# Two-layer sequence block in float32 on one core: frequency halves swapped in every second pair of chunks, border taps of the convolution on four 64x64 quarters of the array

**Trace summary.** The page is one execution under the profiler, slowest core; times in us unless marked ns, Lnnn a source line. Parts: engine busy times, 40 slices in busy tenths (PEclk is TensorE's granted clock), DMA queues, the critical chain, the costliest instruction groups (busy, mean ns, idle before and its releaser), DMA issues. The chain is left out here.

```text
span 6598.5 us, 132201 instructions
## 1 busy us (share of the span) xinstructions
PE 5752.8 (87%) x49916; PEld 3246.0 (49%) x49916; DVE 4530.8 (69%) x7863; ACT 4464.7 (68%) x10040; POOL 74.6 (1%) x151
## 2 busy tenths in 40 slices
PE   7888888888898888898888888898888998888988
PEld 5555544545444555444464555444454445554444
DVE  3777667677667776667747776667776677776676
ACT  2776667776767776767727776767766677767676
POOL 0000000000000000000000000000000000000000
PEclk9999999999999999999999999999999999999999
DMA  3221222211222212222232212222212222112221
GB/s 133 78 57 53 61 70 71 77 52 52 65 65 78 65 52 59 65 71 77 85 89 77 68 49 64 60 71 77 63 48 59 71 71 78 52 53 65 71 71 39
DMA packets 306999, 442.46 MB, mean 67 GB/s; under 512 B 8352, under 2 KB 271008, under 8 KB 271264
## 3 DMA queue, kind: packets, MB, share of 16 engines
q1 hardware_dynamic: 306336, 433.62, 22.7%
HBM read 299.38 MB, written 134.22 MB: 66 GB/s over the span
## 5 line engine op out<-in xcount | busy, mean ns | idle before, releaser
L352 ACT ACTIVATE mid<-pf,cols 128x1024 f32<-128x1024 f32 x1024 | 1119.6, 1106 | 335.8 <-PE pf L807 319.2
L298 ACT ACTIVATE to<-z,vec 128x128 f32<-128x128 f32 x2048 | 816.9, 482 | 762.6 <-DVE z L541 762.6
L298 ACT ACTIVATE to<-z,tap 128x128 f32<-128x128 f32 x2048 | 987.2, 482 | 278.9 <-DVE z L541 278.9
L807 PE MATMUL pf<-xt,w_up 64*128 64x512 f32 x4096 | 1093.3, 628 | 77.1 <-ACT mid L352 77.1
L298 ACT ACTIVATE z<-z,vec 128x128 f32<-128x128 f32 x2048 | 836.4, 482 | 370.8 <-DVE z L541 366.4
L817 PE MATMUL py<-mid,w_down 128*64 128x512 f32 x4096 | 1003.9, 611 | 0.0
L679 PE MATMUL pa<-xa,w_proj 128*128 128x128 f32 x4352 | 978.6, 310 | 16.5 <-issue 10.8
L680 PE MATMUL pa<-xa,w_proj 128*128 128x128 f32 x4352 | 918.3, 296 | 0.0
L664 PE MATMUL pg<-to 128*64 128x65 f32 x4096 | 380.3, 262 | 471.0 <-DVE to L600 469.2
L679 PEld LDWEIGHTS pa<-xa,w_proj 128*128 128x128 f32 x4352 | 741.6, 212 | 82.0 <-issue 41.9
L768 PE MATMUL pf<-to,w_main 128*128 128x512 f32 x1024 | 583.2, 651 | 217.7 <-ACT mid L330 134.7
(11 more groups left out here) (118 smaller groups left out, 7700.8 us busy)
## 6 DMA issues: line engine op xcount, KB each, us to landing
xa<-x_dram SPq DMA_DIRECT2D x68, 1024.0 KB, 6.3
xa<-x_mid_dram SPq DMA_DIRECT2D x68, 1024.0 KB, 6.3
xt<-x_dram SPq DMA_DIRECT2D x64, 1024.0 KB, 6.3
x_mid_dram<-xt SPq DMA_DIRECT2D x64, 1024.0 KB, 5.1
xt<-x_mid_dram SPq DMA_DIRECT2D x64, 1024.0 KB, 6.2
out_dram<-xt SPq DMA_DIRECT2D x64, 1024.0 KB, 5.1
w_proj<-w_proj_dram SPq DMA_DIRECT2D x8, 2072.0 KB, 14.0
w_out<-w_out_dram SPq DMA_DIRECT2D x2, 2048.0 KB, 11.9
```

The costliest lines, as they stand in the source:

```text
L298: last = nc.scalar.activation(dst(i), z[:, s % 2, i, :], ACT.Identity, bias=bias[:, c:c + 1], scale=scale[:, c:c + 1])
L352: nc.scalar.activation(mid[:, u % 4], pf[:, u % 2], ACT.Gelu_apprx_tanh, bias=cols[:, 1 + u % 2:2 + u % 2]).then_inc(mid_done, 1)
L807: last = mm(pf[:, u % 2, par, :], w_up[own, k * P:(k + 1) * P], xt[own, HC * j:HC * (j + 1), 1:T + 1], start=True, stop=True)
```

**Starting point.**

- time, median of 3 runs: 6596.77 us (6589.6 to 6608.86)
- profiled execution, time / span: 6600.35 us / 6598.5 us
- mean granted TensorE clock: 0.942
- PE busy: 5752.8 us (87%)
- DVE busy: 4530.8 us (69%)
- ACT busy: 4464.7 us (68%)
- L768 w_main matmul, x1024: 583.2 us
- L769, L771 w_edge matmuls, x1024 each: 553.8 us each

**Reference program.**

```python
xn = layernorm(x.reshape(b, t, d), ln_attn_g, ln_attn_b)      # d = f * h = 8192
k, v, r = xn @ Wk, xn @ Wv, sigmoid(xn @ Wr)                   # 64 states each
states = scan(s = decay * s + k_t * v_t)                       # over time
x = x + ((r * states) @ Wo).reshape(b, t, f, h)
xn = layernorm(x.reshape(b, t, d), ln_freq_g, ln_freq_b).reshape(b, t, f, h)
# convolution of 3 taps over the 128 frequencies, 64 hidden in and 64 out, zero borders
fo = conv_general_dilated(swapaxes(xn), freq_W, (1,), 'SAME', dimension_numbers=('NCH', 'OIH', 'NCH'))
x = x + gelu(fo + freq_b)
xn = layernorm(x.reshape(b, t, d), ln_time_g, ln_time_b)
to = layernorm(depthwise_causal_conv_over_time(xn, time_W, 3 taps) + time_b, time_ln_g, time_ln_b)
x = x + to.reshape(b, t, f, h)
x = x + (gelu(x @ ffn_W1 + ffn_b1) @ ffn_W2 + ffn_b2)          # 64 -> 256 -> 64 per frequency
```

**Modification.** The host swaps the two frequencies of chunks 2 and 3 in every four chunks, in x, in all weights along the 8192 features, and back in the output. With this order the neighbour that a half of a chunk needs lies on the same or on the other half of the partitions as its target, in all four combinations.

The convolution now works on a whole group of 8 chunks in one call, `conv(it, g)`. Its outputs lie in two PSUM banks, one holds chunks 0, 4, 3, 7 of the group and the other 1, 5, 2, 6. Four full 128x128 matmuls of 256 columns (with the weight matrix of the chunk's kind, straight or swapped) are followed by eight 64x64 matmuls of 256 columns, in two rounds of four, each round using each quarter of the array once. Groups alternate between the old PSUM pair and `py`.

The order of PE's work changes as well. In step s PE issues `attn(s)`, then `gram`, and last `conv(s-1)`, which reads up to the first chunk of group s. For that ACT signals `lead_done` after the first chunk of a group. Weights of the convolution come in one transfer.

```diff
-                        for j in (2 * s - 3, 2 * s - 2):
-                            if 0 <= j < NH:
-
-                                pe.wait_ge(z_used, it * (3 * ZS) + min(HC * (j + 1) // GC + 2, ZS))
-                                if j >= 2:
-                                    pe.wait_ge(fo_done, it * NH + (j - 1))
-                                c = 1 + HC * j
-                                mm(conv_ps[:, j % 2, :], w_main[:, :], to[:, c:c + HC, 1:T + 1], start=True, stop=False)
-                                mm(conv_ps[0:HID, j % 2, :], w_edge[HID:P, :], to[HID:P, c - 1:c + HC - 1, 1:T + 1],
-                                   start=False, stop=True)
-                                mm(conv_ps[HID:P, j % 2, :], w_edge[0:HID, :], to[0:HID, c + 1:c + HC + 1, 1:T + 1],
-                                   start=False, stop=True).then_inc(conv_done, 1)
                         for j in (2 * (s - 2) - 3, 2 * (s - 2) - 2):
                             if 0 <= j < NH:
                                 pe.wait_ge(x2_done, it * NH + (j + 1))
-                                for c in range(HC * j, HC * (j + 1)):
-                                    last = gram(pg, 0, x, c, c == 0, c == CH - 1)
+                                for i in (0, 4, 3, 7) if j % 2 == 0 else (1, 5, 2, 6):
+                                    last = gram(pg, 0, x, GC * (j // 2) + i, j == 0 and i == 0, j == NH - 1 and i == 6)
+                        if 1 <= s <= NG:
+                            conv(it, s - 1)
```

```diff
+                def conv(it, g):
+
+                    if g < NG - 1:
+                        pe.wait_ge(lead_done, it * (NG - 1) + (g + 1))
+                    else:
+                        pe.wait_ge(z_used, it * (3 * ZS) + ZS)
+                    if g >= 2:
+                        pe.wait_ge(fo_done, it * NH + 2 * (g - 1))
+                    bank = [conv_ps[g % 2][:, half, :].rearrange("p (c b t) -> p c b t", b=2, t=T) for half in range(2)]
+                    upper, lower = slice(0, HID), slice(HID, P)
+
+                    def source(i):
+                        c = 1 + GC * g + i
+                        return to[:, c:c + 5:4, 1:T + 1]
+
+                    for kind in range(2):
+                        for half, i in enumerate((3, 2) if kind else (0, 1)):
+                            mm(bank[half][:, kind], conv_w[:, kind, :], source(i), start=kind == 0, stop=False,
+                               skip_group_check=True)
+                    for tap, parts in enumerate([
+                        ((0, upper, 0, upper, -1), (0, lower, 1, upper, 2), (1, upper, 0, lower, 0), (1, lower, 1, lower, 1)),
+                        ((0, upper, 1, upper, 4), (0, lower, 0, upper, 1), (1, upper, 1, lower, 3), (1, lower, 0, lower, 2)),
+                    ]):
+                        for half, outs, kind, ins, i in parts:
+                            last = mm(bank[half][outs, kind], conv_w[ins, 2, tap * HID:(tap + 1) * HID], source(i)[ins],
+                                      start=False, stop=tap == 1, skip_group_check=True)
+                    last.then_inc(conv_done, 1)
```

On ACT the gelu waits for the group's convolution, and the first chunk of a group is signalled:

```diff
+                        if lead is not None and i == 0:
+                            last.then_inc(lead, 1)
...
-                                act.wait_ge(conv_done, it * NH + (j + 1))
+                                act.wait_ge(conv_done, it * NG + (j // 2 + 1))
                                 if j >= 2:
                                     act.wait_ge(x2_done, it * NH + (j - 1))
-                                nc.scalar.activation(fo[:, j % 2, :], conv_ps[:, j % 2, :], ACT.Gelu_apprx_tanh,
-                                                     bias=cols[:, 0:1]).then_inc(fo_done, 1)
+                                nc.scalar.activation(fo[:, j % 2, :], conv_ps[j // 2 % 2][:, j % 2, :],
+                                                     ACT.Gelu_apprx_tanh, bias=cols[:, 0:1]).then_inc(fo_done, 1)
```

More of the change, by code:

```diff
@@ L82, in build @@
         w_down = sb("w_down", [P, 2, HID])
-        w_main = sb("w_main", [P, P])
-        w_edge = sb("w_edge", [P, HID])
+        conv_w = sb("conv_w", [P, 3, P])
         cols = sb("cols", [P, 8])
@@ L112, in build @@
         py = ps("py", [P, 2, 512])
-        attn_ps, conv_ps = pf[:, 0], pf[:, 1]
+        attn_ps, conv_ps = pf[:, 0], [pf[:, 1], py[:, :, :]]
         tap_ps = pf.rearrange("p s a (c t) -> p s (a c) t", t=T)
@@ L145, in build @@
         conv_done = sem("conv_done")
+        lead_done = sem("lead_done")
         fo_done = sem("fo_done")
@@ L154, in build, with by_bank @@
         x4_done = sem("x4_done")
+        def by_bank(x, g, first, half):
+            return x[:, first + GC * g:first + GC * (g + 1), :].rearrange("p (b c) t -> p c b t", c=4)[:, half:4 - half:3 - 2 * half]
         block = ctx.enter_context(nc.Block())
-        N_W_LOADS = 13
+        N_W_LOADS = 8
         N_CONSTS = 15
@@ L224, in _ @@
                     (vec[:, :, :], w["vecs"][:, 0:4]), (vecp[:, 0:W2 + 1], w["vecs"][:, 4:12]), (cols[:, :], w["cols"]),
-                    (w_main[0:HID, 0:HID], w["freq_w"][1]), (w_main[HID:P, HID:P], w["freq_w"][1]),
-                    (w_main[HID:P, 0:HID], w["freq_w"][2]), (w_main[0:HID, HID:P], w["freq_w"][0]),
-                    (w_edge[HID:P, :], w["freq_w"][0]), (w_edge[0:HID, :], w["freq_w"][2]),
+                    (conv_w[:, :, :], w["conv_w"]),
                     (w_up[0:HID, :], w["ffn_w1"]), (w_up[HID:P, :], w["ffn_w1"]),
@@ L290, in halves, with affine @@
                 return [(0, HC, 1), (HC, GC, 2)] if s == 0 else [(0, GC, s + 2)]
-            def affine(dst, it, phase, s, scale, bias, also=None, part=None):
+            def affine(dst, it, phase, s, scale, bias, also=None, part=None, lead=None):
                 for i0, i1, count in halves(s) if part is None else [(*part, s + 2)]:
@@ L323, in tile @@
                         if s < NG:
-                            affine(lambda i: to[:, 1 + GC * s + i, 1:T + 1], it, 0, s, vec[:, G2], vec[:, B2])
+                            affine(lambda i: to[:, 1 + GC * s + i, 1:T + 1], it, 0, s, vec[:, G2], vec[:, B2],
+                                   lead=lead_done if s else None)
                         for j in (2 * s - 3, 2 * s - 2):
                             if 0 <= j < NH:
-                                act.wait_ge(conv_done, it * NH + (j + 1))
+                                act.wait_ge(conv_done, it * NG + (j // 2 + 1))
                                 if j >= 2:
                                     act.wait_ge(x2_done, it * NH + (j - 1))
-                                nc.scalar.activation(fo[:, j % 2, :], conv_ps[:, j % 2, :], ACT.Gelu_apprx_tanh,
-                                                     bias=cols[:, 0:1]).then_inc(fo_done, 1)
+                                nc.scalar.activation(fo[:, j % 2, :], conv_ps[j // 2 % 2][:, j % 2, :],
+                                                     ACT.Gelu_apprx_tanh, bias=cols[:, 0:1]).then_inc(fo_done, 1)
                     for s in range(NG):
@@ L572, in tile @@
                                 dve.wait_ge(fo_done, it * NH + (j + 1))
-                                xh = x[:, HC * j:HC * (j + 1), 1:T + 1]
-                                v.tensor_tensor(xh, xh, fo[:, j % 2].rearrange("p (c t) -> p c t", t=T),
+                                xh = by_bank(x, j // 2, 0, j % 2)[:, :, :, 1:T + 1]
+                                v.tensor_tensor(xh, xh, fo[:, j % 2].rearrange("p (c b t) -> p c b t", b=2, t=T),
                                                 ALU.add).then_inc(x2_done, 1)
@@ L852, in dram, with swap, features_last @@
         return nc.dram_tensor(name, a.shape, F32, kind="ExternalInput").ap()
-    x = np.asarray(inputs["x"]).reshape(BATCH, TPB, T, CH, P)
+    def swap(a, axis):
+        a = np.moveaxis(np.array(a), axis, 0).reshape(CH // 4, 4, 2, HID, -1)
+        a[:, 2:] = a[:, 2:, ::-1].copy()
+        return a
+    def features_last(a):
+        a = np.asarray(a)
+        return np.moveaxis(swap(a, -1).reshape((D,) + a.shape[:-1]), 0, -1)
+    x = features_last(np.asarray(inputs["x"]).reshape(BATCH, TIME, D)).reshape(BATCH, TPB, T, CH, P)
     x_in = dram("x_dram", x.transpose(0, 1, 4, 3, 2).reshape(TILES, P, CH, T))
@@ L862 @@
                                np.ones((D, 1), vecs.dtype)], axis=1)
+        vecs, proj, w_o = features_last(vecs), features_last(proj.T).T, features_last(w["Wo"])
+        taps = w["freq_W"].transpose(2, 1, 0)
+        conv_w = np.stack([np.block([[taps[1], taps[0]], [taps[2], taps[1]]]),
+                           np.block([[taps[1], taps[2]], [taps[0], taps[1]]]),
+                           np.block([[taps[0], taps[2]], [taps[0], taps[2]]])], axis=1)
         zero = np.zeros(P, vecs.dtype)
@@ L869 @@
             "w_out": dram(f"w_out{layer}_dram",
-                          w["Wo"].reshape(STATE, CH // 2, 2, P).transpose(2, 0, 1, 3).reshape(P, CH // 2, P)),
```

(7 more changed lines are left out.)

**Predicted.** The prediction took a serial loop through DVE, ACT and TensorE in the frequency stage as the bound: 320 us more gives 6920 us, plus 70 us for a lower clock, 6990 us, range 6880 to 7200.

**Outcome.** The edit cost 9.3% of the run time.

The changed kernel takes 7211.51 us (median of 4 runs, 7208.51 to 7212.07) against 6601.81 us for the kernel before in the same comparison: ratio 1.0926, 95% interval 1.0909 to 1.0944. That is 610 us more, 19 us for each of the 32 tiles, and above the forecast range of 6880 to 7200 us.

What follows compares the result with a forecast made beforehand.

Steps and rivals of the forecast that it cites:

- Loop of 8.7 us a step at full clock: Frequency stage: DVE, ACT's first chunk, convolution and attention matmuls run in series, 8.7 us a step against 7.05.
- The gain of the convolution itself, about 1.0 us a group: Convolution in the frequency stage: four quarters at once halve the border part, so a group costs about 3.1 us, not 4.1.
- The clock: TensorE in the frequency stage: the 1.2 GHz level doubles its 4.3 us in part of the steps; 70 us, at worst several hundred.
- the 6920 us of the chain: Kernel time with the serial loop, before the clock term: some 10 us more per tile, 320 us over 32 tiles.
- The tail, 2 us won back a tile: End of a tile's frequency stage: the last half group is convolved a step earlier, winning back about 2 us.
- The strongest way to the other side: Frequency stage: DVE's attention wait doesn't follow the convolution, 1.0 us saved per group, about 6340 us; faster by over 0.3%: 0.06.

**Why the direction was right and the size too small.**

**The main cause of the slower time.** The change put the convolution of group s-1 at the end of step s, behind the attention matmuls of step s and in front of those of step s+1, and let it wait for the first chunk of group s. That chunk comes out of the attention output of the same step. The matmuls ran in the order of the program in every timeline here, so a step became a chain of DVE, ACT, TensorE, DVE, with each waiting for the last: 10.23 us a step where it was 7.05 on average. Issuing the attention matmuls of the next step ahead of the convolution, and nothing else, took the kernel from 7211.5 to 6150.8 us, 7% below the kernel before (ratio 0.9322, interval 0.9306 to 0.9338). The new place alone, with the old matmuls, made the kernel before slower by 16% (7650.4 us; ratio 1.1596).

**Loop of 8.7 us a step at full clock: right.** The prediction added 3.84 us on DVE, 0.5 for ACT's first chunk, 3.1 for the convolution, 1.2 for the attention matmuls and 0.1 of wake-up. With idle matmuls (six more whose result nobody uses) in TensorE's wait in steps 2 to 7, which hold the clock at 1.00 there and leave the chain alone, a step took 8.65 us. That kernel took 6951 us, 355 us over the kernel before (6596 in that comparison). Some of the 355 is still clock: the first convolution of a tile, with no idle matmuls ahead of it, ran at the lower level in 31 of 32 tiles and made its step 10.42 us on average instead of 8.48. Without that, an estimate from these steps, the chain alone costs about 290 us, where the prediction had 320.

**The gain of the convolution itself, about 1.0 us a group: right.** The border part takes 1.03 us a group instead of two pairs of 1.0 each, and the full part 1.92 at full clock instead of 2.1. With the new matmuls replaced by the old ones in the kernel with attention ahead, the time rose from 6150.8 to 6439.3 us. In the frequency stage alone the difference is 266 us for 256 groups, 1.04 us each.

**The clock: the term that failed.** The prediction saw that TensorE would be busy for only 5.4 of 8.7 us, and that in the time convolution the granted clock had fallen to 0.51, the 1.2 GHz level, at 7.23 us busy of 10. It then gave this 70 us, a figure that it did not work out, for a lower clock in "a part of the steps". The records of the full part of the convolution were busy for 855 us in the changed kernel and for 512 us, the same instructions, with attention ahead (clock 1.00 in the stretch read): 342 us, five times the term. The idle matmuls, which hold the clock up in six of the seven convolutions of a tile that it strikes, gave back 260 us net (7211.5 to 6951).

The lower clock struck nearly every step, and in the worst place. TensorE waits about 3.5 us for ACT, the clock falls from 1.00 to 0.50 by the end of that wait, and the convolution that follows is the critical piece of the loop: its eight full records take 3.50 us instead of 1.92, 1.58 us a step. From the third step of a tile on no step was shorter than 10.12 us in any of the 32 tiles. In one respect the prediction had feared too much: the lower clock hit only the full part, not the whole 4.3 us a step that it named. The border part and the attention matmuls were busy about as long in the changed kernel (283 and 302 us) as with attention ahead (281 and 303 us).

The main parts of the 610 us are thus the chain, about 290, and the clock, about 340 (an estimate from the length of the frequency stage with and without the idle matmuls gives 346); some 20 us came back in the rest of the tiles. The forecast range ended 280 us above the 6920 us of the chain. With 342 instead of 70 in its sum the forecast would have been 7262 us, 0.7% above the measured 7211.5.

The Trainium skill, "TensorE: Matmul & The Clock Gate", section "HAM oscillation — how this bites in real kernels", describes the pattern: short bursts of matmuls with waits between them, where each burst begins at the lower clock. The trace agrees: in the step from 2985.6 to 2995.8 us the granted clock was 0.50 when the burst began at 2990.1 and 1.00 again from 2993.5. There the waits are for data transfers, here for another engine.

**The tail, 2 us won back a tile: right only at full clock.** From the last attention add of a tile to the sums it took 17.6 us before, 17.4 in the changed kernel, and 15.8 with the idle matmuls.

**The strongest way to the other side** was that DVE's wait for attention would not follow the convolution. In the changed kernel it did: the wait before the add rose from 406.8 to 1044.8 us in total. With that coupling taken away the kernel landed at 6150.8 us, lower than the 6340 us named for it, because the old coupling (7.05 us a step, DVE waiting for attention there too) went with it. Then DVE's adds came every 4.95 us with no wait before them, and both DVE and TensorE were full (19.28 and 20.00 of 20 us).

**What stays open.** Where in a step the clock falls, and for how long, differs between kernels: with the old matmuls in the new place the convolution took 5.77 and 6.91 us in turn, with another order of the border matmuls the low stretch moved into the border part. The runs show the cost and not the rule. Issuing attention ahead in the kernel before, and nothing else, was not run. The nearest is the kernel with the old matmuls in the new place and attention ahead: 6439.3 us, 190 us less than the kernel before beside it. It suggests, and does not show, that much of the 7% came with the order of issue and not with the new matmuls.

**What to carry to other kernels.**

When work moves on an in-order engine, list for each wait what produces it and what stands behind it in that order: if the producer needs work that is queued behind the wait, or right before it in the same step, stages that overlapped are now in series. Here a step came out 1.6 us longer even at full clock, though its convolution was 1 us shorter. Issue what feeds the other engines first, and the work that waits last.

If TensorE then rests for some microseconds a step and its next burst is on the critical loop, price that burst at the lower clock in every step, not in a few. Idle matmuls in the wait are a cheap test: here they gave back 260 us and left the chain as it was. A second test needs no new kernel: compare the mean time of the same matmul lines between two traces.

**What the hardware showed that was not expected.**

- Adding 549 us of useless matmuls made the changed kernel 260 us faster (7211.5 to 6951 us), since they fill a wait and hold the granted clock at 1.00 in the convolutions behind them.
- TensorE's busy time hides a lower clock. It was 5765.3 us in the changed kernel, about the 5752.8 us of the kernel before, though the new convolution is the shorter one; with attention ahead the same 52988 matmul records were busy for 5446.8 us.
- Four 64x64 matmuls do run at a time: 16 records of 256 columns in 1.03 us, against 1.0 us for 4 records of 512 columns on two quarters, twice the work in the same time. The Trainium skill, "TensorEngine Tiling (Array Packing)", section "Tiling Modes", lists 64x64 as four independent tiles; the trace agrees.
- Issuing the border matmuls so that neighbours use two quarters only didn't lengthen them: 1.04 us at full clock, and there too the records began in fours (four at 2763.78 us). Why is open.
